# Attention and a mixture-of-experts layer on one core: the first eight row tiles of the experts loaded in the phase before, and each tile's row number read ahead of a wait

**Profile.** The page is one execution under the profiler, slowest core; times in us unless marked ns, Lnnn a source line. Parts: engine busy times, 40 slices in busy tenths (PEclk is TensorE's granted clock), DMA queues, the critical chain, the costliest instruction groups (busy, mean ns, idle before and its releaser), DMA issues. The chain is left out here.

```text
span 1507.7 us, 30613 instructions
## 1 busy us (share of the span) xinstructions
PE 1340.5 (89%) x9368; PEld 925.3 (61%) x9368; DVE 946.1 (63%) x2610; ACT 827.4 (55%) x1768; POOL 587.0 (39%) x735
## 2 busy tenths in 40 slices
PE   3689999999999999999998756999979999999987
PEld 3345566656665566556555345556558888888876
DVE  6797888788877778777777488443324433444332
ACT  2356666666666656666666456554315544555443
POOL 1123322332233323332332236765305655555545
PEclk9699999999999999999999975899989999999998
DMA  8111111222212111221121042475425666666655
GB/s 278 63 59 64 65 64 64 65 66 67 67 63 70 66 63 66 68 69 64 58 69 49 2 150 90 159 204 177 154 70 92 104 94 95 104 99 95 101 82 74
DMA packets 135531, 134.71 MB, mean 89 GB/s; under 512 B 24016, under 2 KB 129232, under 8 KB 135376
## 3 DMA queue, kind: packets, MB, share of 16 engines
q1 hardware_dynamic: 109648, 98.02, 21.3%
q0 software_dynamic: 25728, 34.75, 13.7%
HBM read 34.49 MB, written 47.33 MB: 54 GB/s over the span
## 5 line engine op out<-in xcount | busy, mean ns | idle before, releaser
L418 ACT ACTIVATE PR<-logit 128x512 f32<-128x512 f32 x640 | 370.2, 604 | 299.8 <-PE logit L566 297.1
L671 DVE CUSTOM_DVE_ANT_0 score<-score,causal 128x384 f32<-128x384 f32 (+1 forms) x512 | 312.5, 639 | 127.1 <-PE score L542 125.0
L351 POOL TENSOR_SCALAR_AFFINE_SELECT PR<-PR 128x640 f32<-128x640 f32 (+2 forms) x384 | 173.0, 483 | 404.4 <-ACT PR L418 404.4
L1563 POOL DMA_INDIRECT out<-e_y,e_rows x136 | 211.0, 1551 | 206.4 <-ACT e_y L1531 173.9
L566 PE MATMUL logit<-QS,KS 98*128 98x256 bf16 (+3 forms) x1024 | 236.4, 301 | 59.3 <-ACT PR L418 36.0
L542 PE MATMUL score<-KS,QS 96*128 96x128 bf16 (+3 forms) x1024 | 274.0, 308 | 13.9 <-DMA KS<-part 7.3
L1466 PE MATMUL e_pu<-ew_hi,e_xT 128*128 x544 | 197.3, 404 | 0.0
L1551 DVE TENSOR_TENSOR e_h<-e_gate,e_pu 128x256 f32<-128x256 f32 x136 | 57.2, 421 | 205.9 <-ACT e_gate L1536 202.8
L566 PEld LDWEIGHTS logit<-QS,KS 98*128 98x128 bf16 x1024 | 87.8, 98 | 128.6 <-ACT PR L418 72.0
L1051 POOL DMA_INDIRECT sorted_rows<-rows,slot x128 | 124.0, 969 | 85.7 <-issue 43.6
L579 PE MATMUL opsum<-PR,V_sb 128*17 128x512 f32 (+3 forms) x2048 | 153.6, 441 | 1.4 <-issue 1.4
(11 more groups left out here) (154 smaller groups left out, 2285.4 us busy)
## 6 DMA issues: line engine op xcount, KB each, us to landing
QS<-part SPq DMA_DIRECT2D x384, 64.0 KB, 2.6
KS<-part SPq DMA_DIRECT2D x384, 64.0 KB, 2.6
e_rows<-sorted_rows SPq DMA_DIRECT2D x136, 129.0 KB, 2.5
out<-sums SPq DMA_DIRECT2D x16, 512.0 KB, 3.2
x_sb<-x SPq DMA_DIRECT2D x3, 2048.0 KB, 18.5
x_sb<-ew SPq DMA_DIRECT2D x12, 512.0 KB, 5.0
out<-e_y,e_rows POOLq DMA_INDIRECT x136, 3.8
x_sb<-x SPq DMA_DIRECT2D x4, 512.0 KB, 5.5
```

The lines of the kernel that those rows point to most:

```text
L351: pool.affine_select(out=v, in_=v, compare_op=ALU.is_ge, fill=0.0, base=0, pattern=([[0, v.shape[1]]] if k < 2 else []) + [[1, P]], channe ...
L418: act.activation(PR[:, g % 2, k // 5, k % 5, :], logit[:, n % 2, :], ACT.Exp).then_inc(logit_free, 1)
L671: dve.tensor_tensor_reduce(out=score[:, n % 3, 0:cols], in0=score[:, n % 3, 0:cols], in1=causal[:, S - cols:S], scale=1.0, scalar=2 * MASK ...
L1563: pool.indirect_dma_start(out=out_dram[:, :], out_offset=bass.IndirectOffsetOnAxis(ap=rows[:, k, D:D + 1].bitcast(U32), axis=0), in_=y[:, ...
```

**Timings so far.**

| | before |
|---|---|
| median of 3 runs | 1515.5 us |
| profiled execution, its own time | 1509.43 us |
| its span | 1507.7 us |
| mean granted TensorE clock | 0.954 of full speed |
| PE busy | 1340.5 us (89%) |
| ACT busy | 827.4 us (55%) |
| DVE busy | 946.1 us (63%) |
| POOL busy | 587.0 us (39%) |
| loads of `e_rows` | 136, 129 KB each, 2.5 us from issue to landing |

**Task.**

```python
x = x + attention(layernorm(x))                       # 16 sequences x 512 tokens, D = 256, 16 heads
xf = layernorm(x).reshape(-1, 256)                    # 8192 tokens
scores = sigmoid(xf @ gate_w.T)                       # 8 experts
_, sel = top_k(scores + expert_bias, 2)
top = take_along_axis(scores, sel)
# each token's row, scaled by its score, goes to its two experts
h = silu(routed @ w1[e].T) * (routed @ w3[e].T)
out_r = (h @ w2[e].T) * scores_sorted[:, None]
shared = silu(xf @ sw1.T) * (xf @ sw3.T) @ sw2.T
x = x + shared.at[tok_idx].add(out_r)
```

**Change tried.** The rows ring of the front and the rows ring of the experts become one buffer that outlives both phases (24 places in the front, of which the experts use the first 8). In its last block, ahead of that block's store, SyncE reads the first eight row numbers, waits for the padding and for all scatters, and issues the first eight loads; the experts' phase issues loads only from tile 8 on. There, the row number is read ahead of the wait for `sent`.

```diff
-    rows = sb("rows", [P, HELD, UNIT, 2, ROW])
+    rows = T.rows[:].rearrange("p (q t c) d -> p q t c d", q=HELD, t=UNIT)
...
+        def first_tiles():
+
+            bases = [sp.value_load(T.base[0:1, t:t + 1], min_val=0, max_val=NE * PITCH + (NE - 1) * P) for t in range(RING)]
+            sp.wait_ge(padded, 16 * NE)
+            for q in range(HELD):
+                sp.wait_ge(scattered[q], 16 * 2 * UNIT * len(range(q, NUNIT, HELD)))
+            settle(sp, T.passed)
+            for t in range(RING):
+                sp.dma_start(T.rows[:, t, :], sorted_dram[bass.ds(bases[t], P), :]).then_inc(T.rows_in[t], 16)
+
         for i in range(NBLK):
+            if i == NBLK - 1:
+                sp.wait_ge(tiled, 1)
+                first_tiles()
             store(i)
...
-            step(dve.tensor_copy(T.base[:], bt[:]))
+            dve.tensor_copy(T.base[:], bt[:]).then_inc(tiled, 1)
...
-    rows = sb("e_rows", [P, RING, ROW])
+    rows = T.rows
...
         def load(t):
             k = t.ring
-            if t.c >= RING:
-
-                sp.wait_ge(sent[k], t.uses(16))
-                sp.sem_inc(done, 1)
+            base = sp.value_load(T.base[0:1, t.c:t.c + 1], min_val=0, max_val=NE * PITCH + (NE - 1) * P)
+            sp.wait_ge(sent[k], t.uses(16))
+            sp.sem_inc(done, 1)
             settle(sp, T.passed)
-            base = sp.value_load(T.base[0:1, t.c:t.c + 1], min_val=0, max_val=NE * PITCH + (NE - 1) * P)
             sp.dma_start(rows[:, k, :], sorted_dram[bass.ds(base, P), :]).then_inc(rows_in[k], 16)
...
-            if t:
+            if t and t.c >= RING:
                 load(t)
...
+    T.rows = sb("rows", [P, HELD * UNIT * 2, ROW])
+    T.rows_in = [ctx.enter_context(nc.semaphore(f"e_rows_in{k}")) for k in range(RING)]
```

More of the change, by code:

```diff
@@ L953, in front @@
     consts, ca, cast, c = sem("g_consts"), sem("g_const_a"), sem("g_cast"), sem("route")
-    tabled = sem("tabled")
+    tabled, tiled = sem("tabled"), sem("tiled")
     w_in = sem("s_w_in")
@@ L1411, in experts @@
     px, pu, ph, py = ps("e_px", 1), ps("e_pu", 2), ps("e_ph", 1), ps("e_py", 2)
-    rows_in = [sem(f"e_rows_in{k}") for k in range(RING)]
+    rows_in = T.rows_in
     sent = [sem(f"e_sent{k}") for k in range(RING)]
```

**Estimate beforehand.** The prediction took TensorE to bound the experts' loop except where rows are late. 1 us net at the seam plus 3.5 in the loop made 4.5 off 1515.5, that is 1511; likeliest 1510 us, between 1501 and 1518.

**Outcome.** New time over old: 0.9896, so faster.

| | before | after |
|---|---|---|
| median | 1509.01 us (12 runs) | 1493.18 us (12 runs) |
| lowest to highest | 1502.6 to 1517.39 us | 1486.43 to 1501.36 us |
| profiled execution, its own time | 1509.43 us | 1493.03 us |
| its span | 1507.7 us | 1491.3 us |
| mean granted TensorE clock | 0.954 | 0.959 |

The ratio after to before is 0.9896, with a 95% interval from 0.9872 to 0.992: about 15.8 us faster, where 4.5 to 5.5 were forecast.

The account below looks back on a forecast made before the run.

Parts of the forecast that it names:

- The loop as the place of the gain: In the experts' loop, the value load of 0.42 us leaves the path from landed scatter to next load: 3.5 us expected.
- a time over 1% lower: Whole kernel: faster by over 1%, chance 4%, against 93% for within 1%.
- the price of a wait: Experts' loop: 0.4 to 0.5 us off each of 11 waits for rows (16.1 us), less for short ones, 3.5 us.
- the median read of 0.27 us and the register work of 0.15 us: Experts' loop: the value load of 0.42 us, leaving the path from a landed scatter to the next load.
- The seam between front and experts: Between front and experts: about 2.8 us come off, the last store goes out 1.7 us later, 1 us net gain.
- the last store's issue: At the seam: eight loads ahead of it in SyncE's queue push it back 0 to 3.3 us, middle 1.7.
- a risk: At the seam: last store 3.3 us late, then queued behind 1 MB of row loads another microsecond or two.
- The saved 2.8 us of read, issue and landing: At the seam: with rows already there, TensorE no longer waits for value load, issue and landing, about 2.8 us off.

**Why the prediction was wrong.**

**The loop as the place of the gain was right, its size was not.** The forecast was 4.5 us less in all, 3.5 of them from TensorE's waits for late rows in the experts' loop, and to a time over 1% lower it gave a chance of 4%. The kernel went from 1509.0 to 1493.2 us, outside the forecast range of 1501 to 1518, and the main cause is one line: the read of a tile's row number taken out from between the landed scatter and the next load. With that line moved alone the kernel took 1496.4 us (ratio 0.9912, 0.9879 to 0.9945), and with a useless read put back in its old place the gain was gone (1510.5 us, ratio 0.9989, 0.9963 to 1.0015).

**The step that failed is the price of a wait: 0.4 to 0.5 us for each of 11 waits, less for the short ones, 3.5 us in all.** The runs show three parts of it, where the forecast had one. The first is the delay itself. The forecast took the median read of 0.27 us and the register work of 0.15 us. But from the landed scatter, which SyncE counts, to the issue of the load it was 0.84 us at the median before and is 0.27 after, as there are more small instructions and gaps around the read. At six tiles behind a change of expert (38, 55, 87, 100, 114 and 121), where the rows are late, the read took 0.49 to 0.60 us before, and that way was 1.1 to 1.2 us and became 0.3: 0.8 to 0.9 us less. The Trainium skill, on the page "DMA: Bandwidth & Descriptors", section "Latency and other measured facts", gives about 600 ns as the floor of `tensor_load`, the instruction that makes this read; here the shortest took 0.262 us, so the measurement decides, and only the reads at the busy moments came near that number.

The second part is the landing, for which the forecast had no term. At tiles 38, 55 and 114 TensorE had the rows 3.4 to 3.5 us behind the issue before and 2.5 to 2.7 us after. Delay and landing together took 1.7 to 1.9 us off each of the waits at tiles 38, 55, 114 and 121, 7.2 us of the 9.5 by which the waits in the loop fell (from 16.1 us in 11 to 6.6 us in 8). The late issue brings the longer landing often, but not always. Over the six tiles, in the profiled executions of the five kernels with a read behind the wait, 15 of 30 loads took 3.2 us or more from issue to TensorE; in those of the three kernels that only read ahead of it none of 18 did, and the longest took 3.14. With the read behind the wait and the first eight loads in the front, all six took 2.4 to 2.7 us. What lengthens a landing there was not isolated.

The third part is the clock, for which the forecast had no term either. A shorter stall saves more than its own length where TensorE's clock had fallen behind the long one. In the profiled execution before, the granted clock was 1.00 while TensorE stood 2.2 us at tile 38, and 0.59 in the tile behind, which took 4.15 us instead of 2.54. It fell so behind four stalls before (tiles 38, 55, 114 and 121), which made the tiles there 6.46 us longer than 2.54, and behind one after (1.61 us): 4.85 us less. That the fall has a price apart from the stall is shown by loads as late with no fall behind them: there the next tile took 2.57 to 2.87 us. In one such execution TensorE made 16 useless transposes while the rows were late, but the clock stayed up behind an unfilled stall of 2.30 us in it too, so what the transposes did for the clock is not shown, and in that kernel's median nothing showed (1507.4 us, ratio 0.9991, 0.9964 to 1.0017). The 4.85 us are what one execution paid, and their share in the medians is open. The Trainium skill, "TensorE: Matmul & The Clock Gate", Part 1 on the HAM clock gate, has the lower rate, 1.2 GHz, as the idle state that activity releases. The trace agrees in so far as the clock falls behind a stall. But stall length alone doesn't decide it. With the loads in the front alone, TensorE stood 3.2 us once and the next tile still took 2.59 us.

Together, 9.5 and 4.85 us are 14.35 of the 16.8 us that the loop lost between the two profiled executions. Another 0.64 us is one of its first tiles (1.96 instead of 2.60 us), where the clock came back sooner.

**The seam between front and experts was forecast to give 1 us and cost 1.5.** There the eight loads are issued ahead of the front's last store. The forecast put the last store's issue between 0 and 3.3 us later and took the middle, 1.7. It came 3.3 us later: the eight reads, their waits and the eight issues took 9.6 us, all of the higher count. The two last stores went from 6.64 to 9.98 us apart, and the last one took 3.9 us to land instead of 2.9, which the forecast named as a risk and left out of its sum. The saved 2.8 us of read, issue and landing were as forecast (the first transpose now stands 0.1 us behind the end of the phase, before it was 3.0). With the same loads issued one block earlier, in an empty stretch of the queue, the seam was 4.3 us shorter in the trace; the kernel's time, 1490.95 us, is not told apart from 1493.2.

**What stays open:** the loads in the front, without the moved read, came out at 1505.4 us (ratio 0.9975, 0.9952 to 0.9998), faster by about 3.6 us though their seam costs 1.4. The buffer's new place was tried alone and gives nothing (1510.7 us, ratio 1.0006). With the loads in the front alone the waits for rows in the loop were nearly as long as before (14.9 us instead of 16.1), but in the execution profiled no fall of the clock followed them. Whether something in the loop answers to the early loads, or the number lies at the edge of chance, the runs don't tell.

**What to carry to other kernels.**

In a ring whose producer waits for a consumer, take everything that doesn't depend on the awaited event to before the wait: an instruction of a quarter of a microsecond between a landed transfer and the next load was worth 12.5 us here, since at several tiles TensorE stood waiting for that load. Price such an instruction at the moments where the ring runs dry, not by its median, and add what the stalled engine pays afterwards. And work put ahead of another instruction in the same queue delays it by all that doesn't fit into the gap, reads and waits included: here 9.6 us in a gap of 6.3. Look for the queue's empty stretch, which here lay one block earlier; the trace shows the seam shorter for it, the medians don't tell.

**What the runs showed of the hardware.**

- SyncE's read of one number from SBUF took 0.262 us at its shortest in the kernel before and 0.66 at its longest (0.86 among the eight reads in the front after), and 0.49 to 0.60 us at six tiles behind a change of expert, where DMA was busy for 0.63 to 0.87 of the time. A load's address by such a read, with the small instructions around it, cost 0.57 us at the median between count and issue (0.84 us, and 0.27 with the read ahead of the wait).
- Eight such reads, the waits and eight issues of 129 KB loads took 9.6 us of SyncE's queue, the eight issues 4.04 of them.
- The granted clock fell behind stalls of 2.1 to 4.2 us in some executions, and did not behind one of 3.2 us in another, at full speed just before in both; behind a fall the next tile took 3.7 to 4.8 us instead of 2.54.
- Executions of the kernel before spread over 15 to 19 us in three groups of 12 to 19 (1501.55 to 1519.07 in one). A single trace shows which stalls exist, but the sum of its stalls is one draw.
